# Gate spreads of a 160-expert stage: one transfer of 1 MB per half in place of two of 512 KB, with experts placed in another order

## The chip, the cores and the metric

The kernel runs on 1 core of a Trainium2 chip. The metric is device time in microseconds for one execution of the whole program. Lower is better. Three executions of the kernel before stand behind the number to beat.

## What is computed

The program is two layers on x of shape (2, 512, 128): a compressed-memory layer, a top-2 feed-forward with 8 experts, a cross attention, and a top-8 feed-forward with 160 experts. The change touches only the last one:

```python
logits = x @ router_w.T + expert_bias[None, :]
probs = jax.nn.sigmoid(logits)
top_w, top_idx = jax.lax.top_k(probs, 8)
top_w = top_w / (jnp.sum(top_w, axis=-1, keepdims=True) + 1e-09) * 2.5
combine = zeros((T, 160)).at[arange(T)[:, None], top_idx].set(top_w)
h1 = jax.nn.silu(jnp.einsum('th,eih->eti', x, w_gate))       # 160 experts, 64 wide
h1w = h1 * combine.T[:, :, None]
routed = jnp.einsum('eti,ehi->th', h1w, w_down)
shared = jax.nn.silu(x @ w_gate_shared.T) @ w_down_shared.T
out = x + routed + shared
```

There are 1024 tokens. Every expert is computed for every token, and the gate (0 for all but 8 experts of a token) weighs the hidden values.

## The kernel before

The program is written by hand, one instruction stream for each engine, with semaphores between them.

The last stage works in 20 rounds (`ROUNDS1`) of 8 experts. The 8 experts stand in 4 pairs, and a pair fills the 128 partitions with its 64 + 64 hidden rows. A round has 4 units (`PER1`): a unit is two pairs for one half (512) of the tokens, 128 partitions x 1024 elements. For a unit TensorE makes the up products (`up1`, L1636), ScalarE takes their silu (`silu1`, L868), VectorE multiplies by the gates (`weigh1`, L1248, the multiply is L1261), ScalarE rounds the product to its high part (`high1`, L875), VectorE takes the low part (`low1`, L1263, at L1265), and TensorE makes the down products (`down1`, L1669) into two accumulators. Every product is three matmuls, high and low parts (L1305 to L1307).

VectorE needs the gates of a unit spread over the partitions: partition p below 64 holds the gate of the first expert of a pair, the others that of the second. In every fourth round (`r % KT == 0`) TensorE makes this spread in PSUM by a selector product (`gates1`, L1652). In the other 15 rounds it comes by DMA: the gates of experts 40 to 159 are turned so that a row of `gate_rows` is an expert (120 rows of 1024 tokens), stored to the DRAM tensor `gate_dram` (L505), and read back with each row repeated for 64 partitions (`spread_gates`, L483). A spread for one round and half has 4 pairs of experts (`ROW_GROUPS`) of 512 tokens: 8 KB on each of 128 partitions. It goes out as two transfers, one for partitions 0 to 63 and one for 64 to 127 (L495). Each partition receives 4 runs of 2 KB, as the 4 rows lie apart in DRAM.

There are three slots for spreads (`NSPREAD`): `turned`, `more_room` and part of `gate`. The spread of index n waits until VectorE has used that of index n - 3 (L487). All spreads and all weight loads (`load_weights`, L476, 512 KB for a round, two buffers `raw`) are issued by SP in one fixed order (L509 to L514): for each round the spread of half 0, the load of the weights four rounds ahead (`NUP`), the spread of half 1. The load of round r waits until the weights of round r - 1 are split into high and low parts (L480). From round 5 on (`SCALAR_FROM`) ScalarE makes the high parts (L888, L897) at fixed places in its program, `high_downs` after the silus and roundings of certain units, and GpSimd makes the low parts (L588, L591).

The place of an expert, that is the round, pair and half of the partitions in which it stands, is decided on the host by the reshape of the weights (L1758 to L1762). The router's gates keep the experts' own numbers, so the row of `gate_dram` that a spread reads must be worked out from the same rule.

Of the kernel before, what the change touches and what calls it, by code (L numbers as in the profile page):

```python
# [4 lines left out]
F32 = mybir.dt.float32  # L5
# [6 lines left out]
P = 128  # L12
B, T, C = 2, 512, 77
NT = B * T // P
HALF = 512
# [13 lines left out]
E1, INTER, TOP, ROUTED_SCALE = 160, 64, 8, 2.5  # L29
# [9 lines left out]
ROW_GROUPS, KT = 4, 4  # L39
EC = E1 // (ROW_GROUPS * KT)  # L40
SELS = EC // 2
BLOCK = E1 // KT
KE = E1 - BLOCK
ROUNDS1 = E1 // (2 * ROW_GROUPS)
# [5 lines left out]
NSPREAD = 3  # L50
# [24 lines left out]
def build_program(nc, x, ctx, conv_w, conv_b, split_in, consts_in, rows_in, bqk_in, w0_in, sel0_in, w1_in, sel1_in, gate_dram,  # L75
# [6 lines left out]
    with stack:  # L82
        def sb(name, shape, dt=F32):
            return stack.enter_context(nc.sbuf_tensor(name, shape, dt))

        def sem(name):
            return stack.enter_context(nc.semaphore(name))
# [47 lines left out]
        gate_rows = sb("gate_rows", [KE, NT * P])  # L135
# [24 lines left out]
        spread = (turned[:, :], more_room[:, :], gate1[:, 2:4, :, :].rearrange("p a n e -> p (a n e)")[:, 0:4 * HALF])  # L160
# [144 lines left out]
        gate_rows_stored = sem("gate_rows_stored")  # L305
        l1_spread = [sem(f"l1_spread{slot}") for slot in range(NSPREAD)]
# [33 lines left out]
        def by_part(a):  # L340

            return a.rearrange("p (i q) -> p i q", i=2)
# [36 lines left out]
        def period_gates(w):  # L379

            r, half, _ = pairs_of(w)
            return r // KT * 2 + half + 1

        def spread_index(r, half):

            return (r - r // KT - 1) * 2 + half

        def spread_units(n):

            r, half = n // 2 + n // (2 * (KT - 1)) + 1, n % 2  # L390
            return PER1 * r + 2 * half + 2
# [31 lines left out]
        def pairs_of(w):  # L423

            r, i = divmod(w, PER1)
            half, first = divmod(i, 2)
            return r, half, 2 * first
# [3 lines left out]
        def load_shifted(eng, b):  # L431

            first = NT // B * b
            pieces = ((shifted, first, 0, P, NCONV), (shifted, first + 2, 0, P, UNITS + C),
                      (shifted, NT + b, 0, 64, UNITS), (shifted, NT + b, 64, CONV_ROWS, UNITS + 64),
                      (shifted, first + 1, 0, 96, NCONV + P), (shifted, first + 1, 96, UNITS - NCONV - P, NCONV + P + 96),
                      (shifted, first + 3, 0, 48, UNITS + C + P), (shifted, first + 3, 48, T - UNITS - C - P, UNITS + C + P + 48))
            for i, (dst, t, p0, p1, row) in enumerate(pieces):
                if i == 2:
                    eng.wait_ge(rows_zeroed, 2)  # L440
                eng.dma_start(dst[p0:p1, t, :], x[b, row:row + p1 - p0, :]).then_inc(shift_loaded, 16)
# [4 lines left out]
        @block.sync  # L446
        def _(sp):

            load_shifted(sp, 0)
            sp.dma_start(resid[:, :, :], x.rearrange("b t d -> (b t) d").rearrange("(n p) d -> p n d", p=P))\  # L450
                .then_inc(x_loaded, 16)
            sp.dma_start(conv_w_sb[:, :, :], conv_w.rearrange("r f o -> f r o")).then_inc(conv_loaded, 16)
            sp.wait_ge(zeroed, 1)
            for b in range(B):
                sp.dma_start(addend[UNITS - NCONV - P:P, b * (NT // B) + 1, :],
                             conv_b.unsqueeze(0).broadcast_to([NCONV, P])).then_inc(add_loaded, 16)
                sp.dma_start(addend[T - C - 3 * P:P, b * (NT // B) + 3, :], ctx[b, :, :]).then_inc(add_loaded, 16)
            for r in range(E0):
                if r >= 2:
                    sp.wait_ge(l0_down_split, 2 * (r - 1))  # L460
                sp.dma_start(raw[r % 2][:, 0:3 * HID0], w0_in[r, :, :]).then_inc(l0_loaded[r % 2], 16)
                if r >= 2:
                    sp.wait_ge(l0_gates, 2 * (r - 1))
                sp.dma_start(sel[r % 2][0:3 * E0, :], sel0_in[r, :, :].bitcast(BF16)).then_inc(l0_sel_loaded[r % 2], 16)

            def stack_queries1():
                sp.wait_ge(q1_hi_ready, 1)
                for g in range(GROUPS):
                    sp.dma_start(q_stack[0:HG * D, g, T:2 * T].bitcast(F32),
                                 q1_hi[g * HG * D:(g + 1) * HG * D, :].bitcast(F32)).then_inc(q1_stacked, 16)  # L470
                sp.wait_ge(q1_lo_ready, 1)
                for g in range(GROUPS):
                    sp.dma_start(q_stack[HG * D:2 * HG * D, g, T:2 * T].bitcast(F32),
                                 q1_lo[g * HG * D:(g + 1) * HG * D, :].bitcast(F32)).then_inc(q1_stacked, 16)

            def load_weights(r):  # L476
                if r < 2:
                    sp.wait_ge(l0_down_split, 2 * E0)
                else:
                    sp.wait_ge(l1_down_split, 2 * (r - 1))  # L480
                sp.dma_start(raw[r % 2][:, :], w1_in[r, :, :]).then_inc(l1_loaded[r % 2], 16)

            def spread_gates(r, half):  # L483
                n = spread_index(r, half)
                slot = n % NSPREAD
                if n >= NSPREAD:
                    sp.wait_ge(l1_hw, spread_units(n - NSPREAD))  # L487
                elif n == 0:
                    sp.wait_ge(parts1_ready, len(GATE_SETS))
                elif n == 1:  # L490
                    sp.wait_ge(combT1_psum, 1)
                rows_of = gate_dram.rearrange("(k g q i) t -> k q i g t", k=KT - 1, g=ROW_GROUPS, i=2)
                for i in range(2):
                    src = rows_of[r % KT - 1, r // KT, i, :, half * HALF:(half + 1) * HALF]
                    sp.dma_start(spread[slot][i * INTER:(i + 1) * INTER, :].rearrange("p (g t) -> p g t", g=ROW_GROUPS),  # L495
                                 src.unsqueeze(0).broadcast_to([INTER, ROW_GROUPS, HALF])).then_inc(l1_spread[slot], 16)

            sp.dma_start(sel1[:, :, :].rearrange("p q c -> p (q c)"), sel1_in.bitcast(BF16)).then_inc(l1_sel_loaded, 16)
            for r in range(2):
                load_weights(r)  # L500
            stack_queries1()
            for r in range(2, NUP + 2):
                load_weights(r)
            sp.wait_ge(gate_rows_ready, 2)
            sp.dma_start(gate_dram, gate_rows[:, :]).then_inc(gate_rows_stored, 16)  # L505
            sp.wait_ge(gate_rows_stored, 16)
            for half in range(2):
                spread_gates(1, half)
            for r in range(2, ROUNDS1):  # L509
                for half in range(2):  # L510
                    if r % KT > 0:
                        spread_gates(r, half)
                    if half == 0 and r + NUP < ROUNDS1:
                        load_weights(r + NUP)  # L514
            for i, (t0, t1) in enumerate(((0, NT // 2), (NT // 2, NT // 2 + 2), (NT // 2 + 2, NT))):
                sp.wait_ge(out_ready, i + 1)
                sp.dma_start(out.rearrange("b t d -> (b t) d").rearrange("(n p) d -> p n d", p=P)[:, t0:t1, :],
                             resid[:, t0:t1, :]).then_inc(stored, 16)
            sp.wait_ge(stored, 48)
# [408 lines left out]
        def _(dve):  # L928
# [146 lines left out]
            rest = tmp0[:, :, :]  # L1075
# [86 lines left out]
            for i in range(B * H):  # L1162
# [7 lines left out]
                if NAT + NT + 2 <= i < NAT + NT + 2 + GROUPS:  # L1170
                    g = i - NAT - NT - 2
# [76 lines left out]
            def weigh1(w):  # L1248
                dve.wait_ge(l1_silu, 2 * w + 2)
                r, half, pair = pairs_of(w)  # L1250
                if r % KT == 0:
                    dve.wait_ge(l1_gates, period_gates(w))
                    gates = psum[:, 2 + pair:4 + pair, :]
                else:
                    n = spread_index(r, half)
                    dve.wait_ge(l1_spread[n % NSPREAD], 32 * (n // NSPREAD + 1))
                    gates = by_part(spread[n % NSPREAD][:, pair * HALF:(pair + 2) * HALF])
                if w >= NHW:
                    dve.wait_ge(l1_hi, w + 1 - NHW)
                    dve.wait_ge(l1_lo, w + 1 - NHW)  # L1260
                dve.tensor_tensor(by_part(weighed[w % NHW]), by_part(silus[w % NSILU]), gates, ALU.mult).then_inc(l1_hw, 1)  # L1261
# [539 lines left out]
```

## Time and profile before

| | |
|---|---|
| median of 3 runs | 415.8 us (415.63 to 419.34) |
| the profiled execution | 417.55 us |
| its span, first to last instruction | 415.8 us |
| TensorE matmul busy | 387.0 us (93%) |
| VectorE busy | 350.5 us (84%) |
| ScalarE busy | 271.2 us (65%) |
| GpSimd busy | 134.1 us (32%) |
| moved by DMA | 50.20 MB |

The span is measured between the first and the last instruction. The execution is 1.75 us longer than its span. Rows of the profile name an engine, a line of the kernel, the tile written and the tile read. A DMA issue (SPq) is the time for which SP is held by issuing it, and "to landing" is the time from its issue to the update of its semaphore. A packet is one contiguous piece that one DMA engine moves. A transfer also has small packets that update the semaphore. The DMA share is that of the core's 16 DMA engines.

### The profile page before, as it was taken

To read this page: it belongs to the slowest core of one execution; us is meant where nothing else is said; L and a number is where in the kernel's file an instruction comes from. 1 tells how busy PE (TensorE), PEld (TensorE's weight loads), DVE (VectorE), ACT (ScalarE), POOL (GpSimd) and SP (SyncE) were. 2 spreads that over 40 slices of the span, in tenths; PEclk is the share of its full clock that TensorE was granted. 3 is DMA by queue.
4 is the path that set the end of the run, shared out by engine and by line. 5 is a ranking of instruction groups with operands and counts; after the bars stand their busy time and mean duration, and the time that the engine had idled before them with its cause. 6 is when DMAs were issued, how large, how long until landed. Compare 5 with 4: busy or idle time off the path is not lost.

```text
span 415.8 us, 5445 instructions
## 1 busy us (share of the span) xinstructions
PE 387.0 (93%) x1740; PEld 284.8 (68%) x1740; DVE 350.5 (84%) x482; ACT 271.2 (65%) x418; POOL 134.1 (32%) x126
## 2 busy tenths in 40 slices
PE   0799999999799899999998999999999999999996
PEld 0687767676564346577876777778887788778884
DVE  2878878877895647887999999989999899999996
ACT  1652545554356664887866767788877787786772
POOL 3144456632012595341131133324322143320000
PEclk9989999999999999999999999999999999999999
DMA  6401111112012023029996698569896789981821
GB/s 186 155 2 38 38 41 38 38 57 101 1 25 52 2 102 103 0 79 218 220 223 169 150 226 210 129 151 196 195 203 161 167 196 225 210 166 51 188 66 51
DMA packets 26300, 50.20 MB, mean 121 GB/s; under 512 B 2447, under 2 KB 6567, under 8 KB 26271
## 3 DMA queue, kind: packets, MB, share of 16 engines
q1 hardware_dynamic: 24759, 47.99, 49.3%
q10 hardware_dynamic: 1512, 1.86, 1.5%
q8 instruction: 14, 0.23, 0.3%
q14 instruction: 15, 0.12, 0.1%
HBM read 48.04 MB, written 1.02 MB: 118 GB/s over the span
## 4 chain that ended last, share of the span: by engine, by line
PE 51%; DVE 20%; issue 15%; ACT 10%; ACTq 1%; DMA 1%; DVEq 0%; POOL 0%; POOLq 0%
PE psum L1305 14%; PE psum L1307 12%; PE psum L1306 12%; DVE hw L1261 5%; DVE values_room L1261 4%; DVE stacks L1265 3%; ACT par_hi L879 3%; ACT stacks L879 2%; PE psum L1508 2%; PE psum L1475 2%; PE psum L1315 2%; PE psum L1548 1%; DVE xn L951 1%; DVE stacks L1039 1%; DVE stats L939 1%
## 5 line engine op out<-in xcount | busy, mean ns | idle before, releaser
L1305 PE MATMUL psum<-xT_hi,w_hi 128*128 128x512 f32 x224 | 92.8, 414 | 2.0 <-ACT conv_x L873 1.3
L1307 PE MATMUL psum<-xT_hi,w_lo 128*128 128x512 f32 x224 | 89.3, 399 | 0.0
L1306 PE MATMUL psum<-xT_lo,w_hi 128*128 128x512 f32 x224 | 88.8, 396 | 0.0
L1265 DVE TENSOR_TENSOR stacks<-hw,stacks 128x1024 fp32r<-128x1024 f32 x40 | 58.4, 1460 | 5.2 <-ACT stacks L879 4.8
L588 POOL TENSOR_TENSOR w_lo<-raw,w_hi 128x512 fp32r<-128x512 f32 x15 | 25.4, 1697 | 112.0 <-ACT w_hi L888 112.0
L879 ACT ACTIVATE stacks<-hw 128x1024 fp32r<-128x1024 f32 x40 | 42.4, 1059 | 24.1 <-DVE hw L1261 24.1
L1305 PEld LDWEIGHTS psum<-xT_hi,w_hi 128*128 128x128 f32 x224 | 42.4, 189 | 20.6 <-issue 5.9
L1307 PEld LDWEIGHTS psum<-xT_hi,w_lo 128*128 128x128 f32 x224 | 42.4, 189 | 10.0
L1306 PEld LDWEIGHTS psum<-xT_lo,w_hi 128*128 128x128 f32 x224 | 42.7, 190 | 8.3
L1305 PE MATMUL psum<-stacks,h_all 128*128 128x512 f32 x96 | 38.3, 399 | 2.6 <-DVE stacks L1265 2.6
L1307 PE MATMUL psum<-stacks,h_all 128*128 128x512 f32 x96 | 37.8, 393 | 0.0
L1306 PE MATMUL psum<-stacks,h_all 128*128 128x512 f32 x96 | 37.7, 393 | 0.0
L555 POOL TENSOR_TENSOR w_hi<-raw,const 128x512 fp32r<-128x512 f32 (+1 forms) x21 | 22.9, 1091 | 43.7 <-DMA raw<-w_in 11.3
L591 POOL TENSOR_TENSOR h_all<-raw,h_all 128x512 fp32r<-128x512 f32 x12 | 22.9, 1908 | 20.3 <-ACT h_all L897 20.3
L1265 DVE TENSOR_TENSOR par_lo<-values_room,par_hi 128x1024 fp32r<-128x1024 f32 x20 | 24.5, 1225 | 3.9 <-ACT par_hi L879 3.9
L1265 DVE TENSOR_TENSOR stacks<-values_room,stacks 128x1024 fp32r<-128x1024 f32 x20 | 26.5, 1323 | 1.2 <-ACT stacks L879 1.2
L873 ACT ACTIVATE silu_more<-psum 128x512 f32<-128x512 f32 x40 | 23.4, 593 | 5.7 <-PE psum L1307 5.6
L879 ACT ACTIVATE stacks<-values_room 128x1024 fp32r<-128x1024 f32 x20 | 21.2, 1059 | 5.1 <-DVE values_room L1261 5.0
L1305 PEld LDWEIGHTS psum<-stacks,h_all 128*128 128x128 f32 x96 | 18.0, 188 | 9.4 <-issue 5.3
L558 POOL TENSOR_TENSOR w_lo<-raw,w_hi 128x512 fp32r<-128x512 f32 (+1 forms) x21 | 23.5, 1118 | 1.6
L813 ACT ACTIVATE gate<-psum 77x512 f32<-77x512 f32 x32 | 17.0, 591 | 6.9 <-PE psum L1548 6.7
L879 ACT ACTIVATE par_hi<-values_room 128x1024 fp32r<-128x1024 f32 x20 | 21.1, 1054 | 0.1
(269 smaller groups left out, 832.8 us busy)
## 6 DMA issues: line engine op xcount, KB each, us to landing
raw<-w_in SPq DMA_DIRECT2D x20, 512.0 KB, 4.5
turned<-gate_dram SPq DMA_DIRECT2D x20, 512.0 KB, 7.7
more_room<-gate_dram SPq DMA_DIRECT2D x20, 512.0 KB, 9.6
gate<-gate_dram SPq DMA_DIRECT2D x20, 512.0 KB, 11.4
raw<-w_in SPq DMA_DIRECT2D x8, 384.0 KB, 3.1
par<-split_in ACTq DMA_DIRECT2D x1, 528.0 KB, 8.6
resid<-x SPq DMA_DIRECT2D x1, 512.0 KB, 4.0
gate_dram<-gate_rows SPq DMA_DIRECT2D x1, 480.0 KB, 3.3
```

The costliest lines, as they stand in the source:

```text
L555: pool.tensor_tensor(high, full, const[:, ONES:ONES + 1].broadcast_to([P, width]), ALU.mult)\
L558: pool.tensor_tensor(low, full, high.bitcast(F32), ALU.subtract).then_inc(done, 1)
L588: pool.tensor_tensor(up_lo[r % NUP], raw[r % 2][:, 0:HALF], up_hi[r % NUP].bitcast(F32), ALU.subtract)\
L591: pool.tensor_tensor(down_lo[r % NDOWN], raw[r % 2][:, HALF:2 * HALF], down_hi[r % NDOWN].bitcast(F32), ALU.subtract).then_inc(l1_down_spl ...
L813: act.activation(exps[:, i % NE, :], bank[head_bank(i)][0:C, :], ACT.Exp, scale=SCALE).then_inc(exp_done, 1)
L873: act.activation(silus[w % NSILU][:, i * HALF:(i + 1) * HALF], bank[up_place[h][0]], ACT.Silu).then_inc(l1_silu, 1)
L879: act.activation(h1_hi[w % NH1], weighed[w % NHW], ACT.Copy).then_inc(l1_hi, 1)
L1261: dve.tensor_tensor(by_part(weighed[w % NHW]), by_part(silus[w % NSILU]), gates, ALU.mult).then_inc(l1_hw, 1)
L1265: dve.tensor_tensor(h1_lo[w % NH1], weighed[w % NHW], h1_hi[w % NH1].bitcast(F32), ALU.subtract)\
L1305: mm(dst, wh, rh, start=start, stop=False)
L1306: mm(dst, wh, rl, start=False, stop=False)
L1307: return mm(dst, wl, rh, start=False, stop=stop)
```

## The change

1. `gate_dram` has the shape (2, 120, 512) in place of (120, 1024): the rows are stored by halves, in two transfers (new L503 and L504), and SP waits for both.
2. Experts 40 to 159 stand in the rounds in another order (`by_place`). The four pairs of a round are now neighbours, so that for each of the two partition halves the four rows of 2 KB lie one behind the other in DRAM, as 8 KB.
3. A spread is one transfer of 1 MB into all 128 partitions of its slot, its source 2 pieces of 8 KB, each repeated 64 times. The wait at L1252 to L1256 counts 16 for each spread in place of 32.

The first experts (0 to 39), the selector rounds, and the instructions of TensorE, VectorE, ScalarE and GpSimd stay as they are.

```diff
-                rows_of = gate_dram.rearrange("(k g q i) t -> k q i g t", k=KT - 1, g=ROW_GROUPS, i=2)
-                for i in range(2):
-                    src = rows_of[r % KT - 1, r // KT, i, :, half * HALF:(half + 1) * HALF]
-                    sp.dma_start(spread[slot][i * INTER:(i + 1) * INTER, :].rearrange("p (g t) -> p g t", g=ROW_GROUPS),
-                                 src.unsqueeze(0).broadcast_to([INTER, ROW_GROUPS, HALF])).then_inc(l1_spread[slot], 16)
+                rows_of = gate_dram.rearrange("h (k q i g) t -> h k q i (g t)", k=KT - 1, i=2, g=ROW_GROUPS)
+                src = rows_of[half, r % KT - 1, r // KT, :, :]
+                sp.dma_start(spread[slot][:, :], src.unsqueeze(1).broadcast_to([2, INTER, ROW_GROUPS * HALF])).then_inc(l1_spread[slot], 16)
...
-            sp.dma_start(gate_dram, gate_rows[:, :]).then_inc(gate_rows_stored, 16)
-            sp.wait_ge(gate_rows_stored, 16)
+            for half in range(2):
+                sp.dma_start(gate_dram[half, :, :], gate_rows[:, half * HALF:(half + 1) * HALF]).then_inc(gate_rows_stored, 16)
+            sp.wait_ge(gate_rows_stored, 32)
...
-                    dve.wait_ge(l1_spread[n % NSPREAD], 32 * (n // NSPREAD + 1))
+                    dve.wait_ge(l1_spread[n % NSPREAD], 16 * (n // NSPREAD + 1))
...
-    gate = arr(L1_ffn_w_gate).reshape(KT, ROW_GROUPS, EC // 2, 2, INTER, P).transpose(2, 0, 5, 1, 3, 4)\
-        .reshape(ROUNDS1, P, ROW_GROUPS * P)
+    def by_place(w):
+        blocks = w.reshape((KT, BLOCK) + w.shape[1:])
+        first = blocks[0:1].reshape((1, ROW_GROUPS, EC // 2, 2) + w.shape[1:])
+        rest = blocks[1:KT].reshape((KT - 1, EC // 2, 2, ROW_GROUPS) + w.shape[1:]).transpose(0, 3, 1, 2, 4, 5)
+        return np.concatenate([first, rest], axis=0)
+
+    gate = by_place(arr(L1_ffn_w_gate)).transpose(2, 0, 5, 1, 3, 4).reshape(ROUNDS1, P, ROW_GROUPS * P)
...
-    gate_dram = nc.dram_tensor("gate_dram", (KE, B * T), F32, kind="Internal").ap()
+    gate_dram = nc.dram_tensor("gate_dram", (2, KE, HALF), F32, kind="Internal").ap()
```

SP's transfers at the start of the stage, before. The first is the store of the gate rows, `turned`, `more_room` and `gate` are the three slots, `raw` a weight load. The numbers behind a name are the destination's pattern.

```order
L505 DMA gate_dram<-gate_rows 120x1024 [waits gate_rows_ready]
L495 DMA turned<-gate_dram 64x4x512 [waits parts1_ready,gate_rows_stored]
L495 DMA turned<-gate_dram 64x4x512
L495 DMA more_room<-gate_dram 64x4x512 [waits combT1_psum]
L495 DMA more_room<-gate_dram 64x4x512
```

The same place after the change:

```order
L504 DMA gate_dram<-gate_rows 120x512 [waits gate_rows_ready]
L504 DMA gate_dram<-gate_rows 120x512
L494 DMA turned<-gate_dram 128x1x2048 [waits parts1_ready,gate_rows_stored]
L494 DMA more_room<-gate_dram 128x1x2048 [waits combT1_psum]
L494 DMA gate<-gate_dram 128x1x2048
```

The store is two transfers of 512 columns and a spread is one transfer, with 128 partitions outermost and 2048 elements in one run. The waits stand where they stood.

Further on in SP's queue, from the spread of round 3, half 1 (`gate`), over those of round 5 (`turned`, `more_room`). The two `raw` rows are the weight loads of rounds 8 and 9. Before:

```order
L495 DMA gate<-gate_dram 64x4x512 [waits l1_hw]
L495 DMA gate<-gate_dram 64x4x512
L481 DMA raw<-w_in 128x1024 [waits l1_down_split]
L495 DMA turned<-gate_dram 64x4x512 [waits l1_hw]
L495 DMA turned<-gate_dram 64x4x512
L481 DMA raw<-w_in 128x1024 [waits l1_down_split]
L495 DMA more_room<-gate_dram 64x4x512 [waits l1_hw]
L495 DMA more_room<-gate_dram 64x4x512
```

After:

```order
L494 DMA gate<-gate_dram 128x1x2048 [waits l1_hw]
L481 DMA raw<-w_in 128x1024 [waits l1_down_split]
L494 DMA turned<-gate_dram 128x1x2048 [waits l1_hw]
L481 DMA raw<-w_in 128x1024 [waits l1_down_split]
L494 DMA more_room<-gate_dram 128x1x2048 [waits l1_hw]
L494 DMA gate<-gate_dram 128x1x2048 [waits l1_hw]
```

Each pair of rows has become one (the last row is the spread of round 6, half 0). The order of spreads and loads is the same, and the load between two spreads still stands ahead of the second.

## Rows read from the trace of the kernel before

**Rows 1.** The page: span, and packets of all transfers.

```profile
span 415.8 us, 5445 instructions
...
DMA packets 26300, 50.20 MB, mean 121 GB/s; under 512 B 2447, under 2 KB 6567, under 8 KB 26271
```

**Rows 2.** Windows: busy time of each engine, 204 to 404 us.

```profile
core 0: us, PE busy (x) PEld busy (x) DVE busy (x) ACT busy (x) POOL busy (x), PEclk, DMA share, GB/s
204.00:404.00 200.00, 196.80 (x853) 153.21 (x852) 191.12 (x161) 153.21 (x233) 52.34 (x29) 1.00 0.79 175
```

**Rows 3.** Line L1261: what ended the idle time before it.

```profile
its engine sat idle before it (us, times) until:
  PE psum L1666: 2.9, 3
  issue: 0.4, 1
```

**Rows 4.** The page, DMA issues: count, KB each, median us to landing.

```profile
turned<-gate_dram SPq DMA_DIRECT2D x20, 512.0 KB, 7.7
...
gate<-gate_dram SPq DMA_DIRECT2D x20, 512.0 KB, 11.4
```

**Rows 5.** Waits of SP's queue: us in total, times, longest us.

```profile
SPq L481 <- POOL h_all L591: 89.2, 11, 10.5
SPq L495 <- DVE values_room L1261: 54.8, 13, 15.3
```

**Rows 6.** Timeline of SP: start us, us held, issue.

```profile
180.20 0.36 SPq L505 DMA_DIRECT2D gate_dram<-gate_rows  x1
183.54 1.33 SPq L495 DMA_DIRECT2D turned<-gate_dram  x2
```

**Rows 7.** DMA, 180.2 to 183.5 us: the store of 120 rows alone.

```profile
DMA packets 135, 0.49 MB, mean 149 GB/s; under 512 B 15, under 2 KB 15, under 8 KB 135
...
gate_dram<-gate_rows SPq DMA_DIRECT2D x1, 480.0 KB, 3.3
```

**Rows 8.** DMA, 57.9 to 61 us: a selector load of 24 rows.

```profile
DMA packets 37, 0.02 MB, mean 7 GB/s; under 512 B 36, under 2 KB 36, under 8 KB 36
...
sel<-sel_in SPq DMA_DIRECT2D x1, 6.0 KB
```

**Rows 9.** DMA, 158 to 162 us: weight loads alone.

```profile
DMA packets 105, 0.36 MB, mean 91 GB/s; under 512 B 16, under 2 KB 16, under 8 KB 105
...
q1 hardware_dynamic: 105, 0.36, 22.4%
```

**Rows 10.** DMA, 391.2 to 398 us: spreads alone.

```profile
DMA packets 662, 1.28 MB, mean 189 GB/s; under 512 B 38, under 2 KB 38, under 8 KB 661
...
q1 hardware_dynamic: 661, 1.28, 92.0%
```

**Rows 11.** DMA share, 183 to 190 us, in 40 slices.

```profile
DMA  0000000000025565646776659478999999999999
```

**Rows 12.** Timeline, end of round 3 to the load of round 8.

```profile
223.24 2.36 DVE L1261 TENSOR_TENSOR hw<-silu_more,gate 128x1024 f32<-128x1024 f32 x1
...
225.52 1.21 DVE L1261 TENSOR_TENSOR values_room<-silu_more,gate 128x1024 f32<-128x1024 f32 x1
...
229.27 1.31 POOL L591 TENSOR_TENSOR h_all<-raw,h_all 128x512 fp32r<-128x512 f32 x1 [4.75 <-ACT h_all L897]
...
230.60 0.33 SPq L481 DMA_DIRECT2D raw<-w_in  x1
```

**Rows 13.** DMA, 145.4 to 149.5 us: one weight load alone.

```profile
raw<-w_in SPq DMA_DIRECT2D x1, 512.0 KB, 3.3
```

**Rows 14.** Timeline of VectorE: first multiply of the last half.

```profile
404.25 1.22 DVE L1261 TENSOR_TENSOR hw<-silu_more,gate 128x1024 f32<-128x1024 f32 x1
```

**Rows 15.** Timeline of TensorE, from 404 us.

```profile
408.44 0.39 PE L1307 MATMUL psum<-stacks,par_lo 128*128 128x512 f32 x1
408.68 0.39 PE L1305 MATMUL psum<-stacks,par_hi 128*128 128x512 f32 x1
```

More of the change, by code:

```diff
@@ L1755 @@
                            axis=2)
-    gate = arr(L1_ffn_w_gate).reshape(KT, ROW_GROUPS, EC // 2, 2, INTER, P).transpose(2, 0, 5, 1, 3, 4)\
-        .reshape(ROUNDS1, P, ROW_GROUPS * P)
-    down = arr(L1_ffn_w_down).reshape(KT, ROW_GROUPS, EC // 2, 2, P, INTER).transpose(2, 0, 3, 5, 1, 4)\
-        .reshape(ROUNDS1, P, ROW_GROUPS * P)
+    def by_place(w):
[4 more added lines that the diff above has]
+    gate = by_place(arr(L1_ffn_w_gate)).transpose(2, 0, 5, 1, 3, 4).reshape(ROUNDS1, P, ROW_GROUPS * P)
+    down = by_place(arr(L1_ffn_w_down)).transpose(2, 0, 3, 5, 1, 4).reshape(ROUNDS1, P, ROW_GROUPS * P)
     w1_in = np.concatenate([gate, down], axis=2)
```

## Prediction

> **What bounds the kernel now.** I read the views in this order: the page, the last stage by windows, who waited for the gate spreads, and then the DMA rows. The span is 415.8 us [rows 1]. The last 232 us of it are the 160-expert stage: from 204 to 404 us TensorE is busy 196.8 of 200 us and VectorE 191.1, at a granted clock of 1.00 [rows 2], so these two pace it and nothing else comes near. It is 20 rounds of 4 units, that is 232 / 20 = 11.6 us a round. The gate spreads are what the change touches. Their consumer is the multiply at L1261, and the list of what ended the idle time before it holds TensorE for 2.9 us and 0.4 us of issue, and no DMA at all [rows 3]. So the 60 transfers of 512 KB are hidden today, though not by much: they land 7.7 to 11.4 us after their issue [rows 4], and the DMA engines are 79% busy through the stage [rows 2]. SP, which issues them, waits 54.8 us in total for VectorE to free a slot and 89.2 us for GpSimd before weight loads [rows 5]. It is early, not late.
>
> **The change part by part.** The permutation of experts 40 to 159 changes data in DRAM and the order in which a sum is taken. No instruction of TensorE, VectorE, ScalarE or GpSimd is added, removed or moved, so it costs 0. It would cost only if a round's weights were read by another pattern, and they are still 128 rows of 4 KB.
>
> The store of the gate rows becomes two of 240 KB. The one of before is issued at 180.20 and lands in 3.3 us, and the first spread is issued at 183.54 [rows 6]. One more issue is 0.35 us. That is +0.35 us if it delays the landing wholly and 0 if not, since the bytes are the same. I take 0.35. Nothing else stands behind this wait but the spreads.
>
> The spreads become 30 issues in place of 60. An issue costs SP 0.6 us today (1.23 us for two, [rows 6]), so SP gains 18 us, all of it in time in which it waits anyway: worth 0.
>
> The threshold of the wait at L1261 (16 for 32) follows the number of transfers and costs nothing.
>
> What is left is how one new spread of 1 MB travels, and this decides. The rows show how the chip shares a transfer out. The store of 120 rows has 135 packets, 15 of them under 512 B [rows 7]: 120 data packets and 15 small end packets. The selector load of 24 rows has 36 packets under 512 B (the 37th there is an instruction fetch, [rows 8]): 24 rows of 256 B and 12 end packets. 15 and 12 are the largest numbers up to 16 that divide 120 and 24, so there is one end packet for each queue that carries a share. Counted so over every transfer (60 spreads of 64 rows 16 each, 28 weight loads 16 each, and so on) I get 2127 end packets, which with 192 selector rows and 128 rows of 36 B is the page's 2447 [rows 1]. The share goes by whole indices of the outermost dimension. Today a spread's outermost dimension is 64 on both sides, so 16 queues. In the new one the destination's is 128 partitions, but the source is written as [2, 64, 2048]: two pieces of 8 KB outermost (four gate rows each), each repeated 64 times. An outermost dimension of 2 can be shared over 2 queues only. No row shows a transfer whose two sides differ, so this step is an extrapolation.
>
> The Trainium skill (DMA: Bandwidth & Descriptors, "Why a DMA increments its semaphore by 16 and not by 1") states a rule for it: the number of queues is the largest up to 16 that divides the slowest dimension, other than 1, of both patterns. The rows agree where both sides are equal (15 and 12), and by the rule the new spread has 2, which leaves the sum below as it is. Were the destination's 128 alone to count, the first rival's sum would hold.
>
> Price on one queue. Undisturbed weight loads in 158 to 162 us: 89 packets of 4 KB in 22.4% of 16 engines for 4.0 us = 14.3 us, 161 ns each [rows 9]. Spreads alone, 391.2 to 398 us: 623 packets of 2 KB in 92.0% of 16 × 6.8 us = 100.1 us, also 161 ns [rows 10]. So 8 KB cost 322 ns at the first rate and 643 ns at the second, and the 64 packets of a queue 20.6 us or 41.2 us. I take 20.6: the slow rate was seen with 16 queues writing into 64 partitions at once, and with two queues that crowd is gone. 41.2 stays as the other end. Today 512 packets of 161 ns over 16 queues make 5.2 us for the same MB.
>
> **The sum.** Thirty spreads queue behind each other on the same two queues. First packet: 183.54 + 0.35 for the second store + 1.4 us from issue to first packet (before, the DMA line stays 0 until the 12th slice of 183 to 190 us, that is 184.9, [rows 11]) = 185.3 us.
>
> Spreads: 30 × 20.6 = 618.0 us. Weight loads of rounds 6 to 19 share these queues, 8 packets each: 14 × 8 × 0.161 = 18.0 us.
>
> Does the queue ever run dry? Three slots let SP run ahead, and within rounds 1 to 3 a spread is always in transit while SP waits. But between the spreads of round 3 and those of round 5 stands the weight load of round 8, whose wait needs the split of round 7, and ScalarE reaches that only after the last multiply of round 3. Before, this took from 223.24 (first multiply of that half) to 230.60 (issue of the load), 7.4 us, of which the first multiply's 2.36 us is 1.15 longer than its usual 1.21 [rows 12]. Now the queue is empty then: 0.6 us landing (a 512 KB load lands in 3.3 us [rows 13], less 1.4 and 1.3 of packets) + 6.2 to 7.4 + 0.35 issue + 1.4 = 8.6 to 9.8 us, say 9. It happens at rounds 4, 8 and 12. Round 16 has no load behind it, so SP runs on. 3 × 9 = 27 us. If SP had the spread queued already it would be 0, so 0 to 30.
>
> Tail: last landing 0.6, and from the first multiply of the last half (404.25, [rows 14]) to the end of the span 11.55 us.
>
> 185.3 + 618.0 + 18.0 + 27 + 0.6 + 11.55 = 860.5 us of span. The profiled execution took 417.55 us for a span of 415.8, so 862 us for it. The median of the runs, 415.8, is 1.75 us below that execution, so and 860 us is the forecast for the median. Compute is covered: a gated half gives VectorE and TensorE some 6 us of work in each 20.6, and an ungated round (12 us) lies inside the transit of the next spread. TensorE now idles. Where its granted clock fell from 2.4 to 1.2 GHz in the tail, the last 12 matmuls (0.23 us apart today, [rows 15]) would add 2.8 us. I leave that in the range.
>
> **The rivals.** *All 16 queues (8%).* If the transfer is shared by its 128 destination partitions, each queue has 8 packets of 8 KB, 8 × 0.322 = 2.6 us a spread. For it: 128 rows on the destination side, like every weight load. Against: the source side has nothing that divides by more than 2. Then the DMA engines become idler, but no engine waits for them today, so 416 us, no change: this is the case that is not slower. The point from which it decides: a spread is 128 × 0.322 = 41.2 us of one queue's work. With q queues thirty take 1236/q us, which fits into the 220 us of the stage from 6 queues on.
>
> The Trainium skill (DMA: Bandwidth & Descriptors, "Rules for kernel authors") speaks for this rival's aim: one transfer into all 128 partitions in place of two into halves. The trace agrees that halves are slow per queue (161 ns for 2 KB). By that rule alone the spread would be the 2.6 us above, and the time 416 us still.
>
> *Two queues at the slow rate (4%).* If 643 ns for 8 KB comes from reading one DRAM row 64 times, the spreads take 30 × 41.2 = 1236 us: 1478 us.
>
> *Two queues, no overlap (6%).* If a slot or SP's order lets only one spread be under way, each pays landing, two multiplies and split, issue and first packet as well, some 9 us: 185.3 + 30 × 29.6 + 18 + 12 = 1103 us. Three slots and the waits in SP's order speak against it.
>
> **How the numbers follow.** Two queues at the fast rate with three gaps: 82%, 860 us. Its own spread: 19.8 to 23 us a transfer and gaps of 0 to 12 us, 825 to 940 us. I give 825 to 960 us, which leaves about 2 in 10 outside. About 1% is what a measurement can tell from no change. Faster by over 1% holds only inside the 16-queue case: 2%. Within 1%: 6%. Slower: 92%.
>
> **What would show it.** Right: spreads landing 20 us and more after issue, with 130 packets each, two of them small. A mean DMA share near 2/16, VectorE waiting for the spread before L1261 some 15 us each time, SP's waits unchanged in kind, and three longer pauses before rounds 5, 9 and 13. Wrong: spreads landing in under 10 us, or a page with 16 small packets a spread. If the landing is 40 us, the rate step failed. If VectorE's waits are longer than the landings allow, the queue step failed.

## The result and the profile after

The changed kernel takes 829.4 us (median of 4 runs, 828.4 to 832.8) against 416.85 us before: a ratio of 1.990, 95% interval 1.978 to 2.002. The forecast was 860 us, in a range of 825 to 960. With four and eight queues (below) the executions of one kernel lie 2 to 4% apart at the same granted clock, so their fastest is compared, and their profiles are of the slowest.

The page of the changed kernel (the DMA line of the chain is in shares of the span):

```profile
span 828.2 us, 5416 instructions
...
PE 448.3 (54%) x1740; PEld 325.4 (39%) x1740; DVE 332.0 (40%) x482; ACT 268.9 (32%) x418; POOL 118.2 (14%) x126
...
PEclk9899999999666668766667966666956565966665
...
DMA packets 14015, 50.20 MB, mean 61 GB/s; under 512 B 1562, under 2 KB 5682, under 8 KB 10146
...
DMA 41%; PE 17%; SPq 14%; another core or an unknown queue 8%; DVE 7%; issue 7%; ACT 4%; ACTq 0%; POOL 0%; DVEq 0%; POOLq 0%
```

Every engine does the work it did before in twice the span, and the chain that ended last is now 41% DMA. The same bytes travel in 14015 packets where it was 26300 [rows 1].

The stage by windows, columns as in [rows 2]:

```profile
core 0: us, PE busy (x) PEld busy (x) DVE busy (x) ACT busy (x) POOL busy (x), PEclk, DMA share, GB/s
205.00:309.00 104.00, 35.99 (x106) 26.92 (x106) 24.95 (x20) 19.37 (x29) 5.04 (x4) 0.66 0.17 65
340.00:816.00 476.00, 200.72 (x690) 150.70 (x688) 138.28 (x133) 121.89 (x188) 27.80 (x22) 0.70 0.16 60
```

VectorE, busy 96% of the stage before, is busy 24% and 29% of these stretches. The DMA share is 0.16 to 0.17, close to 2/16.

What ended VectorE's idle time ahead of the multiply, now L1260:

```profile
its engine sat idle before it (us, times) until:
  DMA more_room<-gate_dram: 144.7, 9
  DMA gate<-gate_dram: 138.5, 9
  DMA turned<-gate_dram: 108.9, 9
```

392 us in 27 waits, on the three slots of the spreads. The three other gated halves wait 30.1 us, which the same list puts under "issue". Before, no DMA stood in this list [rows 3].

DMA from 188 to 203 us, in which only spreads travel:

```profile
DMA packets 97, 0.80 MB, mean 54 GB/s; under 512 B 0, under 2 KB 0, under 8 KB 0
...
q1 hardware_dynamic: 96, 0.79, 12.5%
```

96 packets of 8 KB in 12.5% of 16 engines for 15 us, that is 30.0 us of engine time or 313 ns each. 12.5% is exactly two of the 16 engines. There is no small packet in it, as no spread ends in these 15 us.

SP's timeline (start us, us held):

```profile
182.41 0.61 SPq L494 DMA_DIRECT2D turned<-gate_dram  x1
...
183.63 17.07 SPq L494 DMA_DIRECT2D gate<-gate_dram  x1
200.75 19.53 SPq L481 DMA_DIRECT2D raw<-w_in  x1
...
274.39 11.16 SPq L481 DMA_DIRECT2D raw<-w_in  x1
285.59 1.88 SPq L494 DMA_DIRECT2D turned<-gate_dram  x1
315.36 0.33 SPq L481 DMA_DIRECT2D raw<-w_in  x1
315.73 0.49 SPq L494 DMA_DIRECT2D more_room<-gate_dram  x1
```

The issue of the third spread holds SP for 17.07 us, where an issue took 0.6 us before [rows 6]. The weight load behind it is held too. That is new. It costs nothing here, as the two queues have packets of earlier spreads to move all that time.

VectorE's timeline around round 4 (start, duration, idle before and its end):

```profile
288.16 1.23 DVE L1260 TENSOR_TENSOR hw<-xn,more_room 128x1024 f32<-128x1024 f32 x1 [14.97 <-DMA more_room<-gate_dram]
...
309.15 1.23 DVE L1260 TENSOR_TENSOR hw<-silu_more,gate 128x1024 f32<-128x1024 f32 x1 [15.98 <-DMA gate<-gate_dram]
...
314.07 1.21 DVE L1260 TENSOR_TENSOR hw<-silu_out,psum 128x1024 f32<-128x1024 f32 x1
...
331.90 1.23 DVE L1260 TENSOR_TENSOR hw<-xn,turned 128x1024 f32<-128x1024 f32 x1 [6.64 <-DMA turned<-gate_dram]
```

### The profile page after: what moved, and what is told of

Its sections match the earlier page's. It is cut to its first block, busy times and chain, and to the rows that moved or that the text cites. A ratio compares the mean times of both kernels' runs of the same rounds, so it can differ in the third digit from the quotient of the medians.

```text
span 828.2 us, 5416 instructions
## 1 busy us (share of the span) xinstructions
PE 448.3 (54%) x1740; PEld 325.4 (39%) x1740; DVE 332.0 (40%) x482; ACT 268.9 (32%) x418; POOL 118.2 (14%) x126
## 2 busy tenths in 40 slices
DMA packets 14015, 50.20 MB, mean 61 GB/s; under 512 B 1562, under 2 KB 5682, under 8 KB 10146
## 4 chain that ended last, share of the span: by engine, by line
DMA 41%; PE 17%; SPq 14%; another core or an unknown queue 8%; DVE 7%; issue 7%; ACT 4%; ACTq 0%; POOL 0%; DVEq 0%; POOLq 0%
DMA gate<-gate_dram 22%; DMA more_room<-gate_dram 18%; SPq L481 9%; SPq L494 6%; PE psum L1304 4%; PE psum L1305 3%; PE psum L1306 3%; DVE hw L1260 2%; PE psum L1507 1%; PE psum L1474 1%; DVE values_room L1260 1%; PE psum L1314 1%; PE psum L1547 1%; ACT par_hi L878 1%
## 5 line engine op out<-in xcount | busy, mean ns | idle before, releaser
L1304 PE MATMUL psum<-stacks,h_all 128*128 128x512 f32 x96 | 50.7, 529 | 227.2 <-DVE stacks L1264 227.2
L1304 PE MATMUL psum<-xT_hi,w_hi 128*128 128x512 f32 x224 | 103.0, 460 | 57.7 <-ACT gated L872 43.3
L1305 PE MATMUL psum<-xT_lo,w_hi 128*128 128x512 f32 x224 | 97.9, 437 | 0.0
L1306 PE MATMUL psum<-xT_hi,w_lo 128*128 128x512 f32 x224 | 97.8, 437 | 0.0
L1304 PEld LDWEIGHTS psum<-xT_hi,w_hi 128*128 128x128 f32 x224 | 48.6, 217 | 79.0 <-ACT gated L872 44.7
L587 POOL TENSOR_TENSOR w_lo<-raw,w_hi 128x512 fp32r<-128x512 f32 x15 | 19.2, 1282 | 388.6 <-ACT w_hi L887 388.6
L1304 PE MATMUL psum<-stacks,par_hi 128*128 128x512 f32 x24 | 12.9, 538 | 73.8 <-DVE stacks L1264 73.8
L1264 DVE TENSOR_TENSOR stacks<-hw,stacks 128x1024 fp32r<-128x1024 f32 x40 | 50.1, 1251 | 4.0 <-ACT stacks L878 3.6
L1305 PE MATMUL psum<-stacks,h_all 128*128 128x512 f32 x96 | 46.8, 487 | 0.0
L1306 PE MATMUL psum<-stacks,h_all 128*128 128x512 f32 x96 | 45.9, 478 | 0.0
L1260 DVE TENSOR_TENSOR hw<-silu_more,more_room 128x1024 f32<-128x1024 f32 x5 | 6.1, 1225 | 82.5 <-DMA more_room<-gate_dram 68.1
L1260 DVE TENSOR_TENSOR hw<-conv_x,turned 128x1024 f32<-128x1024 f32 x5 | 6.1, 1225 | 80.8 <-DMA turned<-gate_dram 80.8
L1260 DVE TENSOR_TENSOR hw<-silu_more,gate 128x1024 f32<-128x1024 f32 x5 | 6.1, 1225 | 78.9 <-DMA gate<-gate_dram 78.9
L1260 DVE TENSOR_TENSOR hw<-xn,more_room 128x1024 f32<-128x1024 f32 x5 | 6.1, 1226 | 76.6 <-DMA more_room<-gate_dram 76.6
L1260 DVE TENSOR_TENSOR hw<-silu_out,gate 128x1024 f32<-128x1024 f32 x5 | 6.1, 1226 | 74.7 <-DMA gate<-gate_dram 59.6
L554 POOL TENSOR_TENSOR w_hi<-raw,const 128x512 fp32r<-128x512 f32 (+1 forms) x21 | 22.8, 1087 | 42.9 <-DMA raw<-w_in 11.5
L590 POOL TENSOR_TENSOR h_all<-raw,h_all 128x512 fp32r<-128x512 f32 x12 | 15.5, 1289 | 93.6 <-ACT h_all L896 93.6
## 6 DMA issues: line engine op xcount, KB each, us to landing
raw<-w_in SPq DMA_DIRECT2D x20, 512.0 KB, 35.2
```

The costliest lines, as they stand in the source:

```text
L554: pool.tensor_tensor(high, full, const[:, ONES:ONES + 1].broadcast_to([P, width]), ALU.mult)\
L587: pool.tensor_tensor(up_lo[r % NUP], raw[r % 2][:, 0:HALF], up_hi[r % NUP].bitcast(F32), ALU.subtract)\
L590: pool.tensor_tensor(down_lo[r % NDOWN], raw[r % 2][:, HALF:2 * HALF], down_hi[r % NDOWN].bitcast(F32), ALU.subtract).then_inc(l1_down_spl ...
L1264: dve.tensor_tensor(h1_lo[w % NH1], weighed[w % NHW], h1_hi[w % NH1].bitcast(F32), ALU.subtract)\
L1304: mm(dst, wh, rh, start=start, stop=False)
L1305: mm(dst, wh, rl, start=False, stop=False)
```

## The experiments

The theory: the source's outermost dimension of 2 puts each spread on two queues (a queue is here that of one of the 16 DMA engines, not the `q1` of the profile, which holds all transfers that SP issues), and these two carry 64 packets of 8 KB one after the other. Its first rival: what is slow is the reading of one piece of DRAM many times in packets of 8 KB, whatever the number of queues (rival A). What the number of queues is can be counted. A transfer leaves one small packet on each queue it uses, so the page's count of packets under 512 B must be 2447 before, less 960 for the 60 old spreads, plus 15 for each store more, plus the queues of each new spread.

| kernel | queues a spread, by the theory | small packets, worked out | on its page |
|---|---|---|---|
| changed | 2 | 2447 - 960 + 15 + 30 × 2 = 1562 | 1562 |
| two halves | 16, two transfers | 2447 + 15 = 2462 | 2462 |
| interleaved | 16 | 2447 - 960 + 15 + 30 × 16 = 1982 | 1982 |
| four queues | 4 | 2447 - 960 + 45 + 30 × 4 = 1652 | 1652 |
| eight queues | 8 | 2447 - 960 + 105 + 30 × 8 = 1832 | 1832 |
| sixteen queues | 16 | 2447 - 960 + 225 + 30 × 16 = 2192 | 2192 |

All six come out to the packet. The Trainium skill's rule (DMA: Bandwidth & Descriptors, "Why a DMA increments its semaphore by 16 and not by 1"), that the number of queues is the largest up to 16 that divides the slowest dimensions of both sides, holds in each of them: source counts of 2, 4, 8, 16 and 64 against a destination of 128, and 64 against 64 for the two halves.

### Two halves again

```diff
-                sp.dma_start(spread[slot][:, :], src.unsqueeze(1).broadcast_to([2, INTER, ROW_GROUPS * HALF])).then_inc(l1_spread[slot], 16)
+                for i in range(2):
+                    sp.dma_start(spread[slot][i * INTER:(i + 1) * INTER, :],
+                                 src[i, :].unsqueeze(0).broadcast_to([INTER, ROW_GROUPS * HALF])).then_inc(l1_spread[slot], 16)
```

> The new row layout and the new placement of the experts, but each spread again as two transfers of 512 KB into 64 partitions, each with its one piece of 8 KB repeated 64 times (outermost count 64 on both sides). Queue theory (the source's outermost 2 put the transfer on 2 queues): 16 queues again, 64 packets and 16 small ones a transfer, landing under 15 us, 416 us (413 to 419). Rival A (packets of 8 KB from one piece of DRAM read 64 times are what is slow): the same data from the same piece, so spreads of 20 us or more and over 700 us. Rival B (the placement or the two stores cost something of their own): over 420 us.

Measured: 416.66 us, ratio 1.000 (0.997 to 1.003). So the rows by halves, the second store and the new placement cost nothing, and 8 KB packets from one piece aren't slow enough to be felt. Rival A falls, and with it every rival that puts the time on the rest of the change.

### One transfer, source 64 outermost

```diff
-                sp.dma_start(spread[slot][:, :], src.unsqueeze(1).broadcast_to([2, INTER, ROW_GROUPS * HALF])).then_inc(l1_spread[slot], 16)
+                sp.dma_start(spread[slot][:, :], src.unsqueeze(0).broadcast_to([INTER, 2, ROW_GROUPS * HALF])).then_inc(l1_spread[slot], 16)
...
-    gate = by_place(arr(L1_ffn_w_gate)).transpose(2, 0, 5, 1, 3, 4).reshape(ROUNDS1, P, ROW_GROUPS * P)
+    gate = by_place(arr(L1_ffn_w_gate)).transpose(2, 0, 5, 1, 4, 3).reshape(ROUNDS1, P, ROW_GROUPS * P)
...
-                sel1_in[row, q, 0:INTER] = one
+                sel1_in[row, q, 0::2] = one
```

The order of `down` and the second selector row change likewise.

> One transfer of 1 MB into all 128 partitions as in the change, but with the two experts of a pair on even and odd partitions (weights and selector ordered to match on the host), so that the source is 64 repeats outermost, then the 2 pieces. Queue theory: 64 and 128 share 16, so 128 packets of 8 KB over 16 queues, 8 x 0.313 = 2.5 us of packets, landing in about 4.5 us when alone, DMA share below that of the kernel before, and 416 us (413 to 419), since no engine waited for spreads before. Rival A (one large transfer of 8 KB packets from one piece is slow in itself): over 700 us. Rival C (faster spreads give something back): below 412 us.

Measured: 415.52 us, ratio 0.997 (0.994 to 1.000). This is the transfer that the change describes, 1 MB into all 128 partitions, and it is not slow. DMA from 391.2 to 398 us of the two kernels, first the two halves, then the single transfer:

```profile
DMA packets 148, 0.96 MB, mean 141 GB/s; under 512 B 32, under 2 KB 32, under 8 KB 32
...
q1 hardware_dynamic: 147, 0.94, 62.1%
```

```profile
DMA packets 145, 1.07 MB, mean 157 GB/s; under 512 B 16, under 2 KB 16, under 8 KB 16
...
q1 hardware_dynamic: 144, 1.05, 42.6%
```

115 packets of 8 KB in 62.1% of 108.8 us are 588 ns each. 128 in 42.6% are 362 ns. The same data on the same number of queues is faster in this one transfer. That it is so because all 128 partitions are written is not shown: in the version with sixteen queues below, all 128 are written too, and a packet takes 579 ns in the mean of the stage. But the list for L1260 reads as that of the kernel before:

```profile
its engine sat idle before it (us, times) until:
  PE psum L1665: 2.9, 3
  issue: 0.4, 1
```

### Four and eight queues

```diff
-                sp.dma_start(spread[slot][:, :], src.unsqueeze(1).broadcast_to([2, INTER, ROW_GROUPS * HALF])).then_inc(l1_spread[slot], 16)
+                sp.dma_start(spread[slot][:, :], src.unsqueeze(1).broadcast_to([2 * 2, INTER // 2, ROW_GROUPS * HALF])).then_inc(l1_spread[slot], 16)
...
+                for c in range(2):
+                    sp.dma_start(gate_dram[half, :, c, :, :], gate_rows[:, half * HALF:(half + 1) * HALF]).then_inc(gate_rows_stored, 16)
```

This is the kernel with two copies. With eight queues there are four copies in the place of two.

> As the change, but each piece of 8 KB is stored twice (4 store transfers), so that the source is [4, 32, 2048]. Queue theory: 4 queues, 32 packets of 8 KB each, 10.0 us a spread. 30 x 10.0 = 300 plus 14 weight loads at 1.3 to 2.3 us = 318 to 332 us from the first packet at about 185, then 13.6 us of tail: 517 to 531 us. Rival A (the repeated reading of one piece limits, not the number of queues): each piece is still read 32 times and the queues don't matter, so it stays near 829 us.

> As the change, but each piece is stored four times (8 store transfers, 1.9 MB), source [8, 16, 2048]. Queue theory: 8 queues, 5.0 us a spread, 150 us of transfers within a stage of some 220 us: no longer the bound, 416 to 421 us, of which up to 4 us are the six more stores ahead of the first spread. Rival A: above 500 us.

Measured: 552.3 us at the fastest with four queues (the other execution 563.7) and 473.3 us with eight (the others 484.3 to 490.9). The time falls with the queues, so rival A falls again, but both numbers miss mine: 21 us above the upper end with four and 52 us with eight, where the spreads are still the bound and I had them free. With four queues VectorE waits for spreads all the same, 61.7 and 46.5 us on two of the slots:

```profile
its engine sat idle before it (us, times) until:
  DMA gate<-gate_dram: 61.7, 9
  DMA more_room<-gate_dram: 46.5, 9
```

With eight, DMA from 204 to 208.5 us:

```profile
DMA packets 67, 0.55 MB, mean 122 GB/s; under 512 B 0, under 2 KB 0, under 8 KB 0
...
q1 hardware_dynamic: 67, 0.55, 52.1%
```

67 packets of 8 KB in 52.1% of 72 us are 560 ns each, not 313. Over the whole stage the trace has 507 ns in the mean. So a spread takes 16 × 0.507 = 8.1 us and not 5.0, and thirty of them with the loads' 27 us (below) are 270 us, more than the 220 us of the stage and near the 273.5 us that lie between the first and the last multiply by a spread. With four queues three quarters of the packets take 320 ns or less and one in ten over 509, 351 ns in the mean: thirty spreads are 337 us in place of 300. So a packet's time on one queue is not a constant, it rises with the number of queues at work in these versions.

### Near partitions

```diff
+                for i in range(2):
+                    sp.dma_start(spread[slot][i * INTER:(i + 1) * INTER, :],
+                                 src.unsqueeze(1).broadcast_to([2, INTER // 2, ROW_GROUPS * HALF])).then_inc(l1_spread[slot], 16)
```

> The changed kernel, but each spread is two transfers of 64 partitions, each with both pieces as its source (2 outermost, 32 repeats): 2 queues as in the change, the same bytes, but the queues write partitions 0 to 31 and 32 to 63 at the same time, in place of 0 to 63 and 64 to 127. Half of the partitions so get the gates of the other expert of the pair; nothing is left out. If where the queues write at once sets a packet's time (partitions 32 apart sharing one way in), 8 KB take 0.62 us, a spread 40 us and the kernel about 1420 us. If only the number of queues counts, 0.313 us and 829 to 835 us.

Measured: 838.02 us (one run), much nearer to the second end, and neither is right. The line of the queue from 190 to 200 us, and from 300 to 310 us:

```profile
q1 hardware_dynamic: 40, 0.33, 12.8%
```

```profile
q1 hardware_dynamic: 67, 0.53, 12.8%
```

Both are two engines busy for all of the 10 us (12.8%). In the first 40 packets go through, 512 ns each, in the second 67, of them 65 of 8 KB: 315 ns. So two queues that start on partitions 0 and 32 do slow each other at first, as 0 and 64 did not in the changed kernel. In the first window the two queues start their packets some 40 to 115 ns apart, in the second some 150: they fall out of step and then pass freely. The cost is all at the start: the first multiply by a spread comes 8.0 us later than in the changed kernel (213.07 and 205.12), and the whole is 8.6 us slower. The Trainium skill has a map for this (SBUF — State Buffer, "Door 1: The DMA port swizzle"): partitions 32 apart share a port, those 64 apart don't. The first 10 us agree with it. With four and eight queues in blocks of 32 and 16 partitions several start on one port by that map, which would make the 560 ns. That the map is the cause there is argued and not shown, and only the change of the packet time with the partitions is shown.

### Short runs

```diff
+                for g in range(ROW_GROUPS):
+                    c = slice(g * HALF, (g + 1) * HALF)
+                    sp.dma_start(spread[slot][:, c], src[:, c].unsqueeze(1).broadcast_to([2, INTER, HALF]))\
+                        .then_inc(l1_spread[slot], 16)
```

> The changed kernel, but each spread goes out as four transfers, one for each of the four gate rows of a piece (source 2 outermost, 64 repeats, 512 elements): still 2 queues, but packets of 2 KB. Four times the packets, the same bytes. If the 161 ns for 2 KB of the kernel before belong to the packet size, a spread takes 4 x 64 x 0.161 = 41 us and the kernel some 1440 us. If they come from 16 queues at once on 64 partitions, a packet takes about 80 ns here, a spread 20.5 us, and the kernel 830 to 850 us.

Measured: 868.64 us, ratio 2.088 (2.072 to 2.105), 19 us above the 830 to 850 us of my second case. DMA from 206 to 222 us:

```profile
DMA packets 388, 0.78 MB, mean 49 GB/s; under 512 B 6, under 2 KB 6, under 8 KB 388
...
q1 hardware_dynamic: 388, 0.78, 13.0%
```

382 packets of 2 KB in 13.0% of 256 us are 87 ns each, so the 161 ns of [rows 10] belong to sixteen queues at work at once and not to the size. 4 × 87 ns is 35 ns more than a packet of 8 KB: 64 × 30 × 0.035 = 67 us would follow, and 39 us came. The share of 13.0% is more than two engines' 12.5%, so the recorded times of packets on one queue overlap a little, and that takes off some of it.

### The dry queue

```diff
+                if r > KT and r % KT == 1 and half == 0:
+                    sp.wait_ge(l1_hw, PER1 * (r - 1))
```

> The changed kernel, but the first spread after each selector round (rounds 5, 9, 13, 17) is issued only when VectorE has done all multiplies of the round before that one, so that the two queues run dry there. The prediction had three such gaps of 9 us; the trace of the changed kernel shows none, the spread of round 5 being issued 23 us before the last one of round 3 is used. If an empty queue costs what it stands idle: 0.6 landing + 2.4 two multiplies + 0.5 issue + 1.4 to the first packet = about 5 us, four times: 20 us more than the 829.4 of the change, 845 to 853 us. If something else than the two queues paces the stage, the same 829.

Measured: 847.93 us, ratio to before 2.039 (2.022 to 2.056), 18.5 us above the change. The issue of the spread of round 5, and the multiplies that it and the last spread of round 3 release:

```profile
312.85 0.48 SPq L496 DMA_DIRECT2D turned<-gate_dram  x1
```

```profile
310.42 1.23 DVE L1262 TENSOR_TENSOR hw<-silu_more,gate 128x1024 f32<-128x1024 f32 x1 [15.92 <-DMA gate<-gate_dram]
...
336.34 1.22 DVE L1262 TENSOR_TENSOR hw<-xn,turned 128x1024 f32<-128x1024 f32 x1 [10.10 <-DMA turned<-gate_dram]
```

25.9 us lie between the last half of round 3 and the first of round 5, against 22.8 in the changed kernel (309.15 to 331.90): 3.2 us more here, and 4.0, 4.8 and 4.9 us at the other three places. In this trace no packet of a spread moves for 4.3, 4.2, 4.2 and 4.2 us there, 16.9 us in all, and the span is 17.2 us longer. An empty queue costs about what it stands idle. The two queues are the pace, and there was nothing to cover a gap.

### Small weight loads

```diff
+                c = 1024 if r < NUP + 2 else 16
+                sp.dma_start(raw[r % 2][:, 0:c], w1_in[r, :, 0:c]).then_inc(l1_loaded[r % 2], 16)
```

> The changed kernel, but the 14 weight loads of rounds 6 to 19 move 16 of their 1024 columns, so the products of these rounds use the weights of rounds 4 and 5 for the rest. All waits stand. If the loads cost the two queues what I predicted, 14 x 8 x 0.161 = 18 us, the kernel takes 811 us. If they cost what the landing intervals of the changed kernel show, 32 us beside 29 spreads of 19.9, it takes 797 us. If they cost nothing, 829.

Measured: 801.92 us, ratio 1.928 (1.912 to 1.944): 27.5 us less than the change, 2.0 us for a load, not the 1.29 that its 8 packets take alone. That is between my two figures, and nearer to that from the landing intervals. The packets of 64 B that are left take 10 ns each, so next to nothing of a load's cost remains. The records of the packets show where the rest of the 2.0 us is. When the load of 200.75 moves at last, from 221 to 224 us of the changed kernel, packets of the spreads take up to 639 ns. Over the stage they take 320 ns in the mean, and 315 with the small loads: 5 ns × 64 × 30 are 10 us on each of the two queues, and with 18 us for the loads' own packets that makes 28 us. What in the load slows them is not shown.

### Sixteen queues by eight copies

The edit is that of the four queues, with eight copies and `[2 * 8, INTER // 8, ROW_GROUPS * HALF]`.

> As the change, but each piece of 8 KB stored eight times (16 store transfers, 3.9 MB), source [16, 8, 2048]. Queue theory: 16 queues, 144 packets a spread of which 16 small, and no bound any more: 8 packets of at most 0.62 us are 5 us a spread, 150 us for thirty, within the 220 us of the stage. The 16 stores are held in SP for some 14 us (the eight of the run with four copies took 7.1 us), and there the first spread was used 9 us later than in the kernel before, so 10 to 16 us are lost at the start and not regained: 426 to 433 us. If the repeated reading or the queues' shared way into the partitions bounds also here, above 470 us.

Measured: 426.09 us, ratio 1.024 (1.020 to 1.029), at the lower end of what I expected. VectorE waits once for a spread, the first:

```profile
its engine sat idle before it (us, times) until:
  DMA turned<-gate_dram: 10.5, 1
  PE psum L1666: 2.9, 3
```

These 10.5 us are the 10 us that it is slower. With 2, 4, 8 and 16 queues the kernel takes 829, 552, 473 and 426 us, and with 16 the rest is the price of the stores, whose issues hold SP for 14.2 us ahead of the first spread.

### The single transfer again

The kernel with the source 64 outermost, unchanged.

> The kernel with the two experts of a pair on even and odd partitions and one transfer of 1 MB over 16 queues, once more with more rounds. Theory (no engine waits for spreads, so their speed is worth nothing): 416 us, ratio within 0.995 to 1.003. Rival (the shorter transfers give something back): ratio below 0.99.

Measured: 416.04 us, ratio 1.001 (0.998 to 1.004). Nothing is gained over the kernel before. No version here beats both.

## Why the prediction was right, and where its sum was off

**The number of queues.** Right, and shown: by the small packets of every kernel, and by the two versions of the same transfer, source 2 outermost (829 us) and 64 outermost (416 us). It was the one step without a row, and it decided all: the rows had only transfers with equal sides.

**The parts priced at nothing.** The placement, the second store and SP's halved issues cost nothing (1.000 for the two halves). SP's 18 us were not saved either: single issues were held up to 19.6 us while two or more spreads were under way, which was not foreseen and cost nothing. (The prediction reads 1.23 us for two issues; its row has 1.33 for the first two, and 1.23 is that of later ones.)

**The sum.** 828.2 us of span in place of 860.5, piece by piece:

- up to the first multiply by a spread: 205.1 us where my sum has 185.3 + 20.6 + 0.6 = 206.5. SP issued the first spread at 182.41 us, and the sum has it at 183.89.
- from there to the last one, 609.4 us (205.12 to 814.56) where the sum has 29 × 20.6 + 18 + 27 = 642.4. Undisturbed spreads land 19.9 us apart and not 20.6: 29 × 0.7 = 20.3 us less. The packet takes 313 ns, two of the weight packets' 161 make 322. Between the same two multiplies the kernel with small loads takes 580.9 us, so the loads take 28.5 us and not 18: 10.5 us more, their packets' own time and the slower packets of the spreads. The gaps took nothing and not 27 us. That makes 36.8 us less, and 33.0 were found. The other 3.8 us are in the kernel with small loads too (580.9 us against 29 × 19.9 = 577.1): four of its 29 intervals are 20.6 us, and why is open.
- from the first multiply of the last half to the end 13.6 us and not 11.55.

So the forecast came within 4% partly by luck: the packet time and the gaps were too large, and the loads, too small, offset a part of that.

**The step that failed inside the sum is the gaps.** I took the load of round r to wait for the split of round r - 1, here and in the description of the kernel ahead of the prediction. The code waits for `2 * (r - 1)` counts, two a round from round 0, which is the split of round r - 2. The load issued at 230.60 in [rows 12] is that of round 9, not 8. So what waits for the end of round 3 is the second spread of round 5. In the changed kernel the first one was issued at 285.59 and was under way when the last of round 3 was used at 309.15. The queue never ran dry there, and the three longer pauses that the prediction gave as a sign did not show: before rounds 5, 9 and 13 the first multiplies lie 22.8, 22.5 and 21.9 us apart, and intervals of 21.8 to 22.8 us stand elsewhere too. The experiment that does make it dry gets 17 us of span (18.5 between the medians) for four gaps. My price of 9 us for a gap held the wait for the split besides the empty queue, and here nothing waits so.

**The tail.** TensorE's last products, from the end of the changed kernel:

```profile
819.21 0.63 PE L1306 MATMUL psum<-stacks,par_lo 128*128 128x512 f32 x1
819.64 0.63 PE L1304 MATMUL psum<-stacks,par_hi 128*128 128x512 f32 x1
...
823.19 0.39 PE L1305 MATMUL psum<-par_lo,par_hi 128*128 128x512 f32 x1
823.42 0.40 PE L1306 MATMUL psum<-par_hi,par_lo 128*128 128x512 f32 x1
```

The matmuls are 0.43 us apart at 819 us and 0.23 us near 823 us, the two levels of the clock. I had left this outside the sum and priced it at up to 2.8 us. The tail grew by 2.1. Ahead of these matmuls TensorE stood idle for 15 us, waiting for the last spread's multiply.

**The rivals.** 16 queues, 2 queues at the slow rate, and no overlap: none came. The slow rate was rightly put down to the number of queues at once: the packets of 2 KB took 87 ns with two queues. That it hangs on 64 partitions was not right as far as shown, as sixteen queues in blocks of 8 partitions over all 128 are as slow (579 ns for 8 KB, and 607 ns over the stage for the two halves).

## What to carry to other kernels

Write a DMA so that the outermost counts of both sides have 16 as a divisor, as they stand after the broadcast. Where 2 pieces are each repeated over 64 partitions, that means the 64 repeats outermost, which puts the two pieces on even and odd partitions, or one transfer for each piece; not the 2 pieces outermost. Count the small packets of the profile's page: they tell how many queues each transfer used without any timing. Before a transfer is made faster, look whether any engine waits for it. Here none did, so the faster one was worth nothing and the slower one 413 us.

## What was not expected of the hardware

An issue can hold SP for 17 to 19.6 us when two or more spreads are under way on two queues, and everything behind it in SP's program waits with it, loads for the other 14 queues among them: the weight loads land 35.2 us after issue in the median, against 4.5 us before.

A queue's time for a packet of 8 KB was no constant:

| queues at work and what they write | ns for 8 KB |
|---|---|
| 2, from partitions 0 and 64 (the change, 188 to 203 us) | 313 |
| 2, from partitions 0 and 32 (the first 10 us, in step) | 512 |
| 4, blocks of 32 partitions (mean of the stage) | 351 |
| 8, blocks of 16 partitions (mean of the stage) | 507 |
| 16, blocks of 8 partitions (mean of the stage) | 579 |
| 16, one transfer into 64 partitions (391.2 to 398 us) | 588 |
| 16, the single transfer with the source 64 outermost (391.2 to 398 us) | 362 |

Why sixteen queues that write all 128 partitions take 579 ns in one kernel and 362 ns in the other is open: the number of copies in DRAM and the piece that each partition reads both changed.

TensorE's granted clock, 1.00 over the stage before, is 0.66 to 0.70 in the mean of stretches in which it is busy 36 of 104 and 201 of 476 us: it goes back and forth between 1.2 and 2.4 GHz, as the matmuls of the tail show.
